# Three-layer compressed interaction network: layer 1 from selected and DMA-shifted rows, layer 3 in fp32 on column quarters

**Profile.** The page is one execution under the profiler, slowest core; times in us unless marked ns, Lnnn a source line. Parts: engine busy times, 40 slices in busy tenths (PEclk is TensorE's granted clock), DMA queues, the critical chain, the costliest instruction groups (busy, mean ns, idle before and its releaser), DMA issues.

```text
span 106.9 us, 1553 instructions; the slowest of 8 cores (100.6 to 106.9 us)
## 1 busy us (share of the span) xinstructions
PE 91.8 (86%) x433; PEld 71.0 (66%) x433; DVE 84.0 (79%) x230; ACT 61.5 (58%) x203; POOL 64.1 (60%) x58
## 2 busy tenths in 40 slices
PE   6906699999575599999959999999999999979980
PEld 6904469887342378665536688788787887767970
DVE  0513274799999948999999899999999999997201
ACT  5000332993791045997641699998899979911010
POOL 1000000659499604999999659999789998991000
PEclk9997555899999859999999999999999999999999
DMA  2699999988889997300000000000000000000000
GB/s 84 149 284 228 222 360 315 239 197 200 242 293 212 375 389 277 157 3 0 0 0 6 0 0 12 0 0 3 3 0 3 0 6 0 0 0 0 12 0 12
DMA packets 3994, 11.44 MB, mean 107 GB/s; under 512 B 693, under 2 KB 1130, under 8 KB 3624
## 3 DMA queue, kind: packets, MB, share of 16 engines
q1 hardware_dynamic: 3986, 11.35, 36.8%
HBM read 11.25 MB, written 0.10 MB: 106 GB/s over the span
## 4 chain that ended last, share of the span: by engine, by line
DVE 56%; PE 22%; DMA 8%; issue 7%; SPq 2%; ACT 1%; DVEq 0%
DVE acc L487 24%; DVE xrep L427 12%; DMA staging<-w 8%; PE Sbank L340 5%; DVE w1l L435 3%; DVE x L501 3%; DVE w2hl L453 3%; PE Sbank L255 3%; PE l1bank L255 3%; DVE S L460 2%; DVE x L495 2%; DVE acc L472 2%; PE sbank L319 2%; PE vbank L298 2%; SPq L216 1%
## 5 line engine op out<-in xcount | busy, mean ns | idle before, releaser
L572 POOL TENSOR_TENSOR prod<-prod,prod 128x512 f32<-128x512 f32 x29 | 42.1, 1457 | 9.1 <-ACT prod L387 7.0
L387 ACT ACTIVATE prod<-sbank,xcol 128x128 f32<-128x128 f32 x148 | 42.1, 399 | 9.4 <-PE sbank L296 7.9
L487 DVE SCALAR_TENSOR_TENSOR acc<-vbank,xcol,acc 128x128 f32<-128x128 f32 x138 | 37.9, 340 | 2.6 <-PE vbank L300 2.1
L255 PE MATMUL l1bank<-xrep,w0sym 117*128 117x128 f32 (+5 forms) x42 | 15.7, 488 | 6.8 <-DVE w0sym L506 3.4
L427 DVE TENSOR_TENSOR xrep<-xrep 117x128 f32<-117x128 f32 (+5 forms) x28 | 17.8, 684 | 4.5 <-DMA xrep<-xblk 4.5
L556 POOL TENSOR_TENSOR w1l<-staging,w1h 128x512 fp32r<-128x512 f32 (+1 forms) x4 | 5.0, 1258 | 21.3 <-ACT w1h L349 21.3
L255 PEld LDWEIGHTS l1bank<-xrep,w0sym 117*128 117x128 f32 (+1 forms) x42 | 7.5, 222 | 10.9 <-DVE xrep L427 6.0
L349 ACT ACTIVATE w1h<-staging 128x512 fp32r<-128x512 f32 (+1 forms) x9 | 5.8, 639 | 14.4 <-DMA staging<-w 14.4
L294 PE MATMUL sbank<-w1h,x1h 128*128 128x512 f32 x23 | 11.0, 479 | 1.1 <-ACT prod L387 1.1
L298 PE MATMUL vbank<-w1h,x1l 128*128 128x512 f32 (+1 forms) x23 | 10.6, 462 | 0.6 <-DVE acc L487 0.6
L296 PE MATMUL sbank<-w1h,x1l 128*128 128x512 f32 x23 | 9.3, 402 | 0.0
(11 more groups left out here) (66 smaller groups left out, 147.6 us busy)
## 6 DMA issues: line engine op xcount, KB each, us to landing
staging<-w SPq DMA_DIRECT2D x9, 256.0 KB, 10.8
staging<-w SPq DMA_DIRECT2D x4, 512.0 KB, 11.1
xrep<-xblk SPq DMA_DIRECT2D x1, 1872.0 KB
xd<-xdiag SPq DMA_DIRECT2D x1, 1280.0 KB, 26.6
xrep<-xblk SPq DMA_DIRECT2D x1, 936.0 KB
w0pair<-w SPq DMA_DIRECT2D x3, 234.0 KB
xrep<-xblk SPq DMA_DIRECT2D x2, 234.0 KB
xrep<-xblk SPq DMA_DIRECT2D x1, 468.0 KB
```

What stands on the lines that cost most here:

```text
L255: mm = pe.matmul(l1out[k], w0sym[0:r, t, :], xrep[k][0:r, t + 1, :], start=(t == 0), stop=(t == PT - 1))
L387: op = act.activation(out[:, e * M:(e + 1) * M], sbank[k % RING][:, e * M:(e + 1) * M], ACT.Copy, scale=xcol[:, j * F + f + e:j * F + f + ...
L487: op = dve.scalar_tensor_tensor(a, src, x, a, ALU.mult, ALU.add)
L572: pool.tensor_tensor(p[:, :], o[:, :], p[:, :], ALU.add).then_inc(adds_done[j], 1)
```

**Timings so far.**

| | before |
|---|---|
| time, median of 3 runs (lowest to highest) | 108.05 us (107.65 to 108.93) |
| span of the profiled execution, slowest core (all cores) | 106.9 us (100.6 to 106.9) |
| PE busy | 91.8 us, 86% |
| DVE busy | 84.0 us, 79% |
| POOL busy | 64.1 us, 60% |
| ACT busy | 61.5 us, 58% |
| HBM read | 11.25 MB |

**Computes.**

```python
x0 = xk = inputs                                   # 512 x 39 x 16, fp32
for W in [f0, f1, f2]:                             # 39*39 x 128, 128*39 x 128, 128*39 x 128
    z = einsum('bfd,bgd->bfgd', x0, xk).reshape(b, f * g, d)
    cur = einsum('bpd,pm->bmd', z, W)
    outs.append(cur); xk = cur
return sum(concatenate(outs, axis=1), axis=-1)     # 512 x 384
```

**Change tried.** Layer 1 has two blocks of 512 columns and is finished before layer 2. For the first, x is loaded once (39 rows); TensorE makes the stacked and shifted rows from its head and rest with a 0/1 matrix `sel` that GpSimd and ScalarE write, and VectorE multiplies them out of PSUM. The first two selections (the unshifted rows and t = 0) go in halves of 256 columns. For the second block the shifted rows are loaded, the unshifted ones selected. GpSimd makes w0's symmetric sum and all rests of w1; ScalarE all heads of w1. w2 has a buffer of its own and is used as it is, as is S: layer 3 is fp32, in two halves of 32 batch entries, each in four partial sums on quarters of the columns of the array, which are added at the end. Six of ten groups a tile are VectorE's; x2 is joined by GpSimd, except for the last tile. Tiles go one after another.

```diff
-BLOCKS = [(0, 128), (128, 128), (256, 256), (512, 512)]
-W0_PARTS = [(0, 2), (2, 4), (4, 6), (6, 7)]
+BW = N // 2
+NB = N // BW
+HW = N // 4
+W0_PARTS = [(0, 1), (1, 3), (3, 5), (5, 7)]
-KINDS = ["svsvsvsvsv"] * 2 + ["asvsvsvssv", "svsvsvsvsv", "asvsvsvsvv", "asvsvsvssv", "asvsvsvsvv", "assvsvsvvv"]
-STEPS = [(j, i - j) for i in range(NG + 1) for j in (0, 1) if 0 <= i - j < NG]
-STEPS += [(j, i) for j in range(2, TILES) for i in range(NG)]
+KINDS = ["svsvsvsvvv"] * (TILES - 1) + ["ssvsvsvvvv"]
+STEPS = [(j, i) for j in range(TILES) for i in range(NG)]
-WARM, WARM_LAST, WARM_COLS = 40, 40, 128
+WARM, WARM_COLS = 33, 128
+SHIFTED = [(0, t) for t in range(-1, PT)] + [(1, -1)]
+LOADS = ["w0", "w1", "w2", "z0", "w3", "z1", "w4", "z2", "w5", "z3", "w6", "xcol", "w7", "w8", "w9"]
+AHEAD = 5
+SPLIT = [(0, -1), (0, 0)]
+SUM_AT = {(j + 1, 6): j for j in range(TILES - 2)}
+STORE_AT = {(j + 1, 9): j for j in range(TILES - 2)}
+QUADS = 4
+QUAD_F = [[10, 10, 10, 9], [8, 9, 11, 11]]
+QUAD_OF = [[quad for r in range(max(counts)) for quad in range(QUADS) if r < counts[quad]] for counts in QUAD_F]
+BH = B // 2
...
+        w1raw = sb("w1raw", [P, F * M])
+        w2raw = sb("w2raw", [P, F * M])
-        S = sb("S", [P, F1, 2, B], F32R)
-        w2hl = sb("w2hl", [P, F, 2, M], F32R)
+        S = sb("S", [P, F1, B])
...
         def _(sp):
+            sp.dma_start(xrow[:, c0:c1], xrows[:, c0:c1]).then_inc(x_loaded[0], 16)
             for part, (t0, t1) in enumerate(W0_PARTS):
                 sp.dma_start(w0pair[:, t0:t1, :, :], w0[:, t0:t1, :, :]).then_inc(w0_loaded[part], 16)
+            for what in LOADS:       # xcol, load_z1 or load_w1
...
         def _(pe):
+            def shift(k, t):
+                if (k, t) in SPLIT:
+                    pe.wait_ge(sel_ready, 2 * (SPLIT.index((k, t)) + 1))
+                    for half in range(2):
+                        at = slice(half * HW, (half + 1) * HW)
+                        if t < 0:
+                            pe.wait_ge(rest_ready, half + 1)
+                        pe.matmul(split_bank(t, half)[0:ROWS, at], sel[:, t + 1, :], xhl[:, at],
+                                  start=True, stop=True).then_inc(shift_full if half else half_full, 1)
+                    return
+                ...
+                pe.matmul(shift_bank(k, t)[0:r, :], sel[:, t + 1, 0:r], xhl[:, cols_of(k)],
+                          start=True, stop=True).then_inc(shift_full, 1)
+            def fields_to_y3(half):
+                ...
+                for f in range(F):
+                    if half == 0 and f == 0:
+                        pe.wait_ge(S_stored, TILES // 2)
+                    if half == 1 and f in [f0 for f0, _ in S_PARTS[-1]]:
+                        pe.wait_ge(S_stored, TILES + [f0 for f0, _ in S_PARTS[-1]].index(f))
+                    quad = QUAD_OF[half][f]
+                    last = f == F - 1 - QUAD_OF[half][::-1].index(quad)
+                    mm = pe.matmul(y3bank[half][BH * quad:BH * (quad + 1), 0:M], S[:, f, half * BH:(half + 1) * BH],
+                                   w2raw[:, cols(f, 1)], start=(f < QUADS), stop=last)
...
-            layer1(0, 0, PT)
+            for item in SHIFTED[:AHEAD]:
+                shift(*item)
+            todo = SHIFTED[AHEAD:]
+            for k in range(NB):
+                for t in range(PT):
+                    layer1(k, t)
+                    if todo and (k, t) not in NO_SHIFT:
+                        shift(*todo.pop(0))
...
-            pe.wait_ge(s_done, len(S_STEPS))
-            keep_warm(sbank[0], WARM_LAST)
-            sum_d(TILES - 1)
-            for f in range(F):
-                mm = pe.matmul(Sbank[:, 0:2 * M], S[:, f, :, :].rearrange("p h b -> p (h b)"),
-                               w2hl[:, f, :, :].rearrange("p h m -> p (h m)"), start=(f == 0), stop=(f == F - 1))
+            sum_d(TILES - 2)
+            fields_to_y3(0)
+            pe.wait_ge(s_done, len(S_STEPS))
+            sum_d(TILES - 1)
+            fields_to_y3(1)
...
         def _(act):
+            for i in range(4):
+                head_w1(i)
             head_x1(0)
+            for i in range(4, NG):
+                head_w1(i)
             head_x1(1)
             act.wait_ge(xcol_loaded, 16)
             for j, i in STEPS:
                 if KINDS[j][i] != "v":
                     scale(j, i)
-                ...                                  # heads of w1, x1, w2
...
         def _(dve):
+            def products(k, t):
+                r = rows_of(t)
+                if k:
+                    dve.wait_ge(z1_loaded[...], 16)
+                    shifted = z[0:r, t, cols_of(k)]
+                    unshifted = shift_bank(k, -1)[0:r, :]
+                else:
+                    dve.wait_ge(shift_full, SHIFT_AT[k, t] + 1)
+                    shifted = shift_bank(k, t)[0:r, :]
+                    unshifted = base[0:r, :]
+                dve.tensor_tensor(z[0:r, t, cols_of(k)], shifted, unshifted, ALU.mult).then_inc(z_ready, 1)
-                if (j, i) in W1L_AT:
-                    rest_w1(W1L_AT[j, i])
-                if (j, i) in Z_AT:
-                    products(*Z_AT[j, i])
-                ...                                  # folds of x2, rests of S and w2
...
         def _(pool):
+            for i in range(NG):
+                rest_w1(i)
+            for j in range(TILES):
                 for k in range(len(ADDS[j])):
                     add(j, k)
                 fold(j)          # now also adds acc of VectorE and gives x2
```

More of the change, by code:

```diff
@@ L24 @@
 PT = -(-SHIFTS // SPT)
-BLOCKS = [(0, 128), (128, 128), (256, 256), (512, 512)]
-NB = len(BLOCKS)
-X_CUT = 4
-W0_PARTS = [(0, 2), (2, 4), (4, 6), (6, 7)]
+BW = N // 2
+NB = N // BW
+HEADS = 4
+HW = N // HEADS
+REST_ROW = 64
+ROWS_HL = REST_ROW + F
+SEL = F + SPT * PT - 1
+W0_PARTS = [(0, 1), (1, 3), (3, 5), (5, 7)]
 TILE = 128
@@ L68 @@
[L68 to L78, removed]
@@ L87 @@
-W2L_AT = {(2, 9): [0], (3, 1): [2], (3, 7): [4], (4, 6): [6], (5, 0): [7], (5, 6): [8], (6, 0): [9]}
+WARM, WARM_COLS = 33, 128
+SHIFTED = [(0, t) for t in range(-1, PT)] + [(1, -1)]
+Z1_PARTS = [(0, 2), (2, 4), (4, 6), (6, 7)]
+LOADS = ["w0", "w1", "w2", "z0", "w3", "z1", "w4", "z2", "w5", "z3", "w6", "xcol", "w7", "w8", "w9"]
+SHIFT_AT = {item: u for u, item in enumerate(SHIFTED)}
+AHEAD = 5
+NO_SHIFT = [(0, 3), (0, 4)]
+SEL_PARTS = [(-1, 0), (0, 1), (1, 4)]
+SEL_BY_ACT = (4, PT)
+SYM_AFTER = [[], [0], [1, 2, 3]]
@@ L112, in sem @@
             return ctx.enter_context(nc.semaphore(name))
-        xrep = [sb(f"xrep{k}", [ROWS, PT + 1, w]) for k, (_, w) in enumerate(BLOCKS)]
-        w0pair = sb("w0pair", [ROWS, PT, 2, M])
+        xrow = sb("xrow", [F, SEL + N])
+        xhl = sb("xhl", [ROWS_HL, N], F32R)
+        sel = sb("sel", [ROWS_HL, PT + 1, ROWS], F32R)
+        base = sb("base", [ROWS, BW])
+        z = sb("z", [ROWS, PT, N])
+        w0pair = sb("w0pair", [P, PT, 2, M])
         w0sym = sb("w0sym", [ROWS, PT, M])
-        staging = sb("staging", [P, F * M])
-        w1raw, w2raw = staging, staging
+        w1raw = sb("w1raw", [P, F * M])
+        w2raw = sb("w2raw", [P, F * M])
         w1h = sb("w1h", [P, F * M], F32R)
@@ L146, in cin @@
         Sbank = ps("Sbank")
-        Sbanks = [[(Sbank, l1bank)[j % 2], sbank[1]] for j in range(TILES)]
-        l1out = [bank[:, 0:w] for bank, (_, w) in zip((l1bank, Sbank, l1bank, l1bank), BLOCKS)]
+        Sbanks = [[l1bank if j in (0, 2) else Sbank, sbank[1]] for j in range(TILES)]
+        y3bank = [l1bank, vbank[0]]
+        l1out = [l1bank[:, :], Sbank[:, :]]
+        shift_banks = [sbank[0], vbank[1], sbank[1], vbank[2]]
+        base_bank = [vbank[0], sbank[2]]
         zeros_ready = sem("zeros_ready")
         table_ready = sem("table_ready")
-        xa_loaded = [sem(f"xa_loaded{i}") for i in range(2)]
-        x_loaded = [sem(f"x_loaded{k}") for k in range(NB)]
+        x_loaded = [sem(f"x_loaded{i}") for i in range(len(X_PARTS))]
+        gap_ready = sem("gap_ready")
+        head_ready = sem("head_ready")
+        rest_ready = sem("rest_ready")
+        sel_ready = sem("sel_ready")
+        sel_act_ready = sem("sel_act_ready")
+        half_full = sem("half_full")
+        shift_full = sem("shift_full")
+        base_ready = sem("base_ready")
         w0_loaded = [sem(f"w0_loaded{i}") for i in range(len(W0_PARTS))]
@@ L157, in cin @@
         w2_loaded = [sem(f"w2_loaded{i}") for i in range(len(W2_LOADS))]
+        z1_loaded = [sem(f"z1_loaded{i}") for i in range(len(Z1_PARTS))]
         xcol_loaded = sem("xcol_loaded")
@@ L166, in cin @@
         w1h_ready = sem("w1h_ready")
[L167 to L169 removed]
+        w1l_ready = sem("w1l_ready")
         v_full = sem("v_full")
@@ L180, in cin @@
         S_stored = sem("S_stored")
[L181 to L189, removed]
+        y3_full = [sem(f"y3_full{quad}") for quad in range(QUADS)]
+        y3_first = sem("y3_first")
+        y3_summed = sem("y3_summed")
         y_stored = sem("y_stored")
```

(231 more changed lines are left out.)

161 lines of the change are left out of this document (64 added, 97 removed).

**Effect.** Change in run time: -10.7%.

| | before | after |
|---|---|---|
| time | 107.65 to 108.93 us (four runs) | 96.41 and 96.62 us |
| ratio (95% interval) | | 0.893 (0.883 to 0.902) |
| span of the profiled execution (all cores) | 106.9 us | 94.6 us (90.3 to 94.6) |
| PE busy | 91.8 us | 86.2 us |
| DVE busy | 84.0 us | 68.5 us |

Two of the four executions after took 106.0 and 106.6 us, with a granted clock of 0.81 to 0.84 on two cores of one die, and are left out of the ratio, but not of the median of all four, 101.31 us.

What follows compares the result with a forecast made beforehand. VectorE was taken to bound the kernel before, GpSimd after. First addition at 26.5 us and eight tiles of 7.0 us, less one addition, end at 81.6 us; the end brings 90.2 us span, 91.3 us time, between 87 and 98.

Steps and rivals of the forecast that it cites:

- VectorE carries too much between the groups, and the change relieves it: Middle: 56% of the chain of waits runs through VectorE; splits of w2 and S go away, w1's move to GpSimd.
- VectorE's term of the forecast: Layer 2 on VectorE: 23 scaled additions a tile, four in 0.93 us, need about 5.4 us.
- GpSimd, at 7.0 us a tile, becomes the pace, just above TensorE's 6.8 us: Each tile: GpSimd's three additions, two folds and last addition take 6.8 us, near 7.0 with gaps, and set the pace.
- The forecast's sum for TensorE: Each tile on TensorE: 29 full matmuls at 0.23 us need about 6.8 us.
- The loads up to the last piece of w1 are in at 23.5 us, and GpSimd's first addition comes at 26.5 us: Start: about 5.4 MB at 2.67 us a slice; then a head, x1's head and two scaled pieces before GpSimd's first addition.
- the forecast's own way to be slower: Shifted rows late, tiles from near 31 us, layer 3 quarters in sequence, VectorE at 7.8 us a tile: about 110 us.
- GpSimd ends at 81.6 us: End of layer 2: eight tiles of 7.0 us, less one addition, after GpSimd's first addition at about 26.5 us.
- Half of layer 3 is hidden behind the last fold, and the quarters overlap, 3.5 us for the other half: End: half runs during the last tile's fold; the other 39 fp32 matmuls take 3.5 us overlapped, 8.4 us in sequence.
- About 97 us if the quarters do not overlap: Layer 3 at the end: the other half's 39 matmuls run one behind the other, 8.4 us, giving about 97 us.
- the 8.6 us forecast: End: 1.6 us for fold, sum over d and store, 3.5 us for layer 3's other half, 3.5 us sums and output.
- The 1.1 us allowed between span and time: Whole kernel: likely end at 90.2 us of span, about 91.3 us of time.

**Why the forecast was right in the time, and where its sum was wrong.**

The main cause of the gain: in the kernel before, VectorE made 14 products of layer 1 between the groups of layer 2, 15.1 us of its time, and TensorE waited for it (busy for 8.59 of the 13 us from 24 to 37 us, while VectorE was busy for all 13). The change makes all products ahead of layer 2, where VectorE waits for loads anyway (busy for 5.14 of the 9.84 us from 13.46 to 23.3 us). Both directions were tried. With layer 3 of the change alone the kernel took 104.8 us, 0.964 of before; with the late products left out of that kernel as well it took 97.3 us, 0.886; and the changed kernel, 0.893, went back to 0.972 (0.960 to 0.984) when 14 such products were added to its tiles 1 and 2. So of the gain of 10.7 percentage points about 3.6 are the end and about 7 the middle. The products are worth 7.9 points when they are left out, and 5.8 to 7.9 when they are added (5.8 by the fastest run, the profiled one of 104.0 us).

Part of that price is TensorE's clock, which was granted at 0.92 before from 37 to 56 us and at 1.00 without the late products. No run separates it from the waiting, but the cores of the two profiled executions bound it. Before, one core kept its full clock and took 100.6 us, still 7.7 to 10.3 us more than the three cores with the full clock after, 90.3 to 92.9 us (the end, 2.9 us, is in that); the others, at 0.92 to 0.97, took 101.2 to 106.9 us. So most of the 12.3 us by which the longest span shrank are there without the clock. The core before, then the fastest of the three after:

```profile
core 3: 100.6 us, clock 1.000
```

```profile
core 6: 90.3 us, clock 1.000
```

The products were dear also because of where they stood. In the kernel before, four of 256 columns take 5.70 us beside four additions of GpSimd that take 5.92 us. VectorE, then GpSimd, each from its own timeline:

```profile
30.98 5.70 DVE L427 TENSOR_TENSOR xrep<-xrep 117x256 f32<-117x256 f32 x4
```

```profile
30.48 5.92 POOL L572 TENSOR_TENSOR prod<-prod,prod 128x512 f32<-128x512 f32 x4
```

In the changed kernel with products added, three of them beside three additions of GpSimd took 1.2 us each, and the four made after GpSimd had stopped 0.35 us each; VectorE, then GpSimd:

```profile
38.86 3.62 DVE L596 TENSOR_TENSOR z<-base,z 117x256 f32<-117x256 f32 x3
...
43.44 1.41 DVE L596 TENSOR_TENSOR z<-base,z 117x256 f32<-117x256 f32 x4
```

```profile
38.06 4.13 POOL L626 TENSOR_TENSOR prod<-prod,prod 128x512 f32<-128x512 f32 x3
42.28 0.79 POOL L633 TENSOR_TENSOR prod<-prod 128x256 f32<-128x256 f32 x1
```

The Trainium skill, SBUF — State Buffer, section "Who interferes with whom", says that a VectorE instruction with two SBUF inputs contends with a GpSimd instruction that reads SBUF, and that the ports they share are an exclusive lock, so that one of them blocks. The traces agree, one product to one addition, with the durations above. The changed kernel's own products of 512 columns have one operand in PSUM and take 0.68 to 0.69 us in every record, also in those from 14.15 to 15.44 us, beside which GpSimd makes rests of w1 without a pause (11.15 to 15.25 us). How much of the gain is this contention, and how much the products' own length, no run separates.

Point by point:

- "VectorE carries too much between the groups, and the change relieves it": held. Its busy time fell from 84.0 to 68.5 us. The forecast named the splits of w2 and S first. They weren't the main part: without them and with the new layer 3 the last scores ended at 94.3 us instead of 95.0. The products were. VectorE's term of the forecast, 5.4 us for the 23 additions of a tile, was low too: they took 6.35 us (50.8 us busy in eight tiles). That stays below TensorE's pace and did not reach the time.
- "GpSimd, at 7.0 us a tile, becomes the pace, just above TensorE's 6.8 us": wrong. TensorE is the pace with 7.27 us a tile, in every tile. The forecast's sum for TensorE left out the sum over d, 0.54 us a tile. GpSimd's additions became faster, 1.29 us instead of the 1.48 us that was carried over, and its folds 0.74 instead of 0.95 us: 3 x 1.291 + 2 x 0.739 + 0.46 = 5.8 us. The rates had been taken from 60 to 90 us of the kernel before, where VectorE still split w2 and S; with layer 3 of the change alone an addition took 1.29 us in that same stretch. The two errors cancelled: 7.0 was forecast, 7.27 measured, and that they lie so close is luck, as it is the pace of another engine.
- "The loads up to the last piece of w1 are in at 23.5 us, and GpSimd's first addition comes at 26.5 us": wrong by 5.4 us; it came at 31.9 us. By 23.65 us 4.99 MB had landed, not 5.4, at 216 to 222 GB/s for four of the slices. ScalarE ended its last head of w1 only at 28.0 us and GpSimd its last rest of w1 at 30.7 us; it then waited 1.2 us more for scaled pieces, which hang on TensorE. GpSimd's start:

```profile
24.77 5.94 POOL L608 TENSOR_TENSOR w1l<-w1raw,w1h 128x512 fp32r<-128x512 f32 x5 [2.46 <-ACT w1h L389]
31.88 4.17 POOL L618 TENSOR_TENSOR prod<-prod,prod 128x512 f32<-128x512 f32 x3 [1.17 <-ACT prod L435]
```

  The start that counts is TensorE's, as it sets the pace, and the forecast's sum lacked its last matmuls of layer 1, which follow the last shifted rows (23.3 us) and must end before the first group: 4.54 us at a granted clock of 0.68. With fillers in TensorE's waits they took 2.84 us. Late shifted rows were part of the forecast's own way to be slower, with tiles from 31 us on; they began at 28.6 us. Putting the shifted rows first in the queue did not help, 98.2 us: x1's head then waited for w1.
- "GpSimd ends at 81.6 us": it ended at 87.5 us, later by the late start.
- "Half of layer 3 is hidden behind the last fold, and the quarters overlap, 3.5 us for the other half": right in mechanism. The first half ended at 88.48 us and x2 of the last tile was ready at 88.28 us, so it was hidden but for 0.2 us. The other half took 1.99 us up to the end of its first quarter, where the sums begin, and 2.72 us in all. "About 97 us if the quarters do not overlap" was too cheap: with the same matmuls ordered one quarter after the other the kernel took 106.5 us, as both halves then stood in the chain, 7.41 and 7.43 us, while the forecast had counted one. From GpSimd's last addition to the end there were 7.1 us instead of the 8.6 us forecast.
- Sum: 90.2 us of span was forecast, 94.6 measured: 5.4 us from GpSimd's start, 0.5 from there to its last addition, less 1.5 from the end. The time was forecast as 91.3 us and measured as 96.5; it lay within 87 to 98, near the upper end. The 1.1 us allowed between span and time were 1.8.

The Trainium skill, TensorEngine Tiling (Array Packing), section "Key Properties", says that different tiles of the array can load weights and multiply in parallel. The trace agrees: 39 fp32 matmuls (78 records) with 32 columns of weights took 2.31 and 2.72 us in turn, and 7.41 and 7.43 us when each quarter's stood together.

**What to carry to other kernels.**

Before an elementwise instruction is interleaved with a pipeline, look at which memory its operands lie in and who runs beside it: with two SBUF operands a product of 117 x 256 beside a busy GpSimd took 1.2 to 1.4 us where the same instruction alone took 0.35 us. When the work of a bottleneck engine goes away, add up everything that the next engine does per round, small matmuls too, and take no duration from a stretch whose neighbours will change. An early load that must be waited for on TensorE can cost twice, once for the wait and once for the clock after it; fillers gave the second part back here.

**What the runs showed of the hardware that was not expected.**

- The order of narrow matmuls decides their price: the same 78 records took 2.3 to 2.7 us with the four quarters in turn and 7.4 us with each quarter's in a row.
- GpSimd's addition of 512 columns had a mean of 1.46 us before, 1.33 us with layer 3 changed alone, and 1.29 us after and with the late products left out.
- On the core with the long span the granted clock fell to 0.68 on average from 23.3 to 28.6 us (0.54 from 24 to 26 us, so mostly the lower level, 1.2 GHz), after TensorE had stood idle for 0.90 and 1.66 us with 2.3 us of matmuls between. On a second core it was 0.50 from 22 to 24 us, after a wait of 2.19 us. The six other cores of the same execution kept 1.00 from 20 to 30 us with waits of up to 1.92 us, so a wait of that length does not always cost the clock. With the waits filled all eight kept 1.00.
- The spans of the cores differ by 4.3 us (90.3 to 94.6), and so do their starts of layer 2: 24.28 us on the earliest core, where the last shifted rows landed at 20.7 us, and 28.56 us on the latest, where they landed at 23.3 us and the clock was low.
